# Layer norm of x and the splits of the attention's weights: moved from a stage of their own into the projection phases

### What does this kernel compute?

```python
def _layernorm(x, axis=-1, eps=1e-05):
    m = jnp.mean(x, axis=axis, keepdims=True)
    v = jnp.var(x, axis=axis, keepdims=True)
    return (x - m) / jnp.sqrt(v + eps)
...
    q = (x @ Wq).reshape(B, N, H, D).transpose(0, 2, 1, 3)
    kv = (context @ Wkv).reshape(B, M, 2, H, D).transpose(2, 0, 3, 1, 4)
    k, v = (kv[0], kv[1])
    attn = jnp.einsum('bhnd,bhmd->bhnm', q, k) * SCALE
    attn = jnp.where(mask[:, None, :, :], attn, -jnp.inf)
    attn = jax.nn.softmax(attn, axis=-1)
    out = jnp.einsum('bhnm,bhmd->bhnd', attn, v)
    out = out.transpose(0, 2, 1, 3).reshape(B, N, C)
    return out @ Wo
...
x = x + _L0_xattn_ref(_layernorm(x, axis=-1), ctx_1024, mask_BxSxS2_bf1, L0_xattn_Wq, L0_xattn_Wkv, L0_xattn_Wo)
x = x + _L0_ffn_ref(_layernorm(x, axis=-1), ...)
```

### What does the change do?

`prepare` is gone. In the first iteration of each batch (`it % HALVES == 0`), the two chunks of x come as rows into their raw buffer, VectorE takes their moments and normalises them in place, TensorE transposes them into four PSUM banks, ScalarE copies them back into the same raw buffer, and SP stores them to `xnT` for the second iteration of the batch. The orders on TensorE, ScalarE and VectorE in those phases are written out anew. The weights of the first half of the heads are split at the start of `attend` and stored; those of the second half are split by GpSimd in twelve pieces between the attention blocks of iteration 0, in the way in which the heavy weights already were, which move to other blocks. The last iteration no longer prefetches for one that doesn't come.

```diff
-def prepare(nc, x, wq, wkv, ctxT, xnT, w_split, first_w, first_raw, consts):
...
-PIECES = 8
-PIECE_EVERY = BLOCKS // PIECES
+W_PIECES, HEAVY_PIECES = 3 * KT, 2 * D * FH // (P * PW)
+LAST_W_PIECE = W_PIECES - 1
+PIECES_AT = [tuple(range(W_PIECES)) + (13, 15)]
+PIECES_AT += [tuple(range(0, BLOCKS, 2)) + (BLOCKS - 1,)] * 6
+PIECES_AT += [tuple(range(0, BLOCKS, 2))]
+def piece_at(it, j):
+    return sum(len(at) for at in PIECES_AT[:it]) + PIECES_AT[it].index(j)
...
-def attend(nc, ctxT, mask, xnT, w_split, first_w, raw_0, attT, r_row, w1_heavy, w2_heavy, w1_split, w2_split,
-           consts):
-    ident = consts["ident"]
+def attend(nc, x, wq, wkv, ctxT, mask, xnT, w_split, attT, r_row, w1_heavy, w2_heavy, w1_split, w2_split, consts):
...
-        whi, wlo = first_w
+        whi, wlo = (sb(n, [P, KT, 3, HC], F32R) for n in ("b_whi", "b_wlo"))
+        raw_0 = sb("b_raw_0", [P, KT, CH])
+        stats, mv = sb("b_stats", [P, 4, 6]), sb("b_mv", [P, 4, 2])
+        sd, rstd = sb("b_sd", [P, 4]), sb("b_rstd", [P, 4])
         mask_in = sb("b_mask_in", [P, NT, M], U8)
+        with ExitStack() as weighing:
+            w_in = sb("b_w_in", [P, KT, 3, HC], F32, weighing)
...
+        def of_rows(it, c):
+            return it % HALVES == 0 and not ORDER[c][0]
+        def nth_of_rows(it, c):
+            return it // HALVES * X_CHUNKS + ORDER[c][1]
         def chunk_hi(act, it, c, pieces):
             for n in pieces:
+                if of_rows(it, c):
+                    act.wait_ge(x_copied, nth_of_rows(it, c) * KT + n + 1)
...
+                    if c == 5 and it % HALVES == 0:
+                        sp.wait_ge(xn_stored, 16 * (it // HALVES * X_CHUNKS + 1))
+                    if c == 0 and it:
+                        sp.wait_ge(xn_stored, 16 * X_CHUNKS * ((it - 1) // HALVES + 1))
                 of_context, n = ORDER[c]
-                if of_context:
+                if of_rows(it, c):
+                    src = x_rows[b * N + n * CH:b * N + (n + 1) * CH, :].rearrange("(t p) d -> p t d", p=P)
+                elif of_context:
...
+            def store_normed(b, it, c):
+                n = ORDER[c][1]
+                sp.wait_ge(x_copied, (nth_of_rows(it, c) + 1) * KT)
+                sp.dma_start(rows_by_tile(xnT[:, b * N + n * CH:b * N + (n + 1) * CH], KT),
+                             raws[RAW_SLOT[c]][:, :, :]).then_inc(xn_stored, 16)
+            def load_raw_weights(n):
+                w = (wq[:, 0:HC], wkv[:, 0:HC], wkv[:, D:D + HC])[n]
+                sp.dma_start(w_in[:, :, n, :], rows_by_tile(w, KT)).then_inc(w_raw[n], 16)
+            def store_weights(half):
+                for weights, part in ((whi, 0), (wlo, 1)):
+                    sp.dma_start(w_split[half, part], f32(weights[:, :, :, :].rearrange("p k a n -> p (k a n)"))
+                                 ).then_inc(w_stored, 16)
...
+            load_raw_weights(1)
+            load_chunk(0, 0, 0)
+            load_raw_weights(2)
+            load_chunk(0, 0, 2)
+            load_raw_weights(0)
+            load_chunk(0, 0, 3)
+            load_chunk(0, 0, 1)
+            sp.wait_ge(w_is_lo, 3)
+            store_weights(0)
             for it in range(B * HALVES):
                 b, half = it // HALVES, it % HALVES
-                next_b = (it + 1) // HALVES % B
+                next_b = (it + 1) // HALVES
                 for nt in range(NT):
                     load_mask(b, it, 0, nt)
-                for c in range(2, CHUNKS):
+                for c in range(2 if it else 4, CHUNKS):
+                    if c == 5 and half == 0:
+                        store_normed(b, it, 2)
                     load_chunk(b, it, c)
+                if half == 0:
+                    store_normed(b, it, 4)
                 for j in range(BLOCKS):
-                    if j % PIECE_EVERY == 0:
-                        if j:
-                            store_piece(it, j // PIECE_EVERY - 1)
-                        load_piece(it, j // PIECE_EVERY)
+                    if j in PIECES_AT[it]:
+                        if piece_at(it, j):
+                            store_piece(piece_at(it, j) - 1)
+                        load_piece(piece_at(it, j))
...
+                    if j == 2 and it < B * HALVES - 1:
                         load_chunk(next_b, it + 1, 0)
                         wait_alone(sp, passed, tile_done, 4 + it * TILES + TILES)
-                        load_weights(1 - half)
+                        sp.wait_ge(w_stored, 32)
+                        if it:
+                            load_weights(1 - half)
+                    if j == LAST_W_PIECE + 2 and it == 0:
+                        sp.wait_ge(piece_stored, 16 + 32 * W_PIECES)
+                        load_weights(1)
...
+                if it == 0:
+                    pool.wait_ge(w_is_lo, 3)
...
+                    if j in PIECES_AT[it]:
+                        split_piece(piece_at(it, j))
...
+            def weight_hi(n):
+                act.wait_ge(w_raw[n], 16)
+                act.activation(whi[:, :, n, :], w_in[:, :, n, :], ACT.Copy).then_inc(w_is_hi, 1)
+            def deviation(it, c):
+                act.wait_ge(mv_done, nth_of_rows(it, c) + 1)
+                act.activation(sd[:, :], mv[:, :, 1], ACT.Sqrt, bias=eps[:, :]).then_inc(sd_done, 1)
+            def copy_turned(it, c):
+                act.wait_ge(x_turned, nth_of_rows(it, c) + 1)
+                for k in range(KT):
+                    act.activation(raws[RAW_SLOT[c]][:, k, :], ps[:, SB + k, :], ACT.Copy).then_inc(x_copied, 1)
+            weight_hi(1)
             chunk_hi(act, 0, 0, range(KT))
+            weight_hi(2)
+            weight_hi(0)
+            act.wait_ge(eps_ready, 1)
             for it in range(B * HALVES):
-                for c in range(CHUNKS):
-                    if c + 1 < CHUNKS:
-                        chunk_hi(act, it, c + 1, range(KT))
-                    split_hi(act, it, c)
+                if it % HALVES == 0:
+                    chunk_hi(act, it, 1, range(KT))
+                    split_hi(act, it, 0)
+                    deviation(it, 2)
+                    split_hi(act, it, 1, 0, 2)
+                    copy_turned(it, 2)
+                    chunk_hi(act, it, 2, range(KT))
+                    deviation(it, 4)
+                    split_hi(act, it, 1, 2, 4)
+                    chunk_hi(act, it, 3, range(KT))
+                    split_hi(act, it, 2)
+                    copy_turned(it, 4)
+                    for c in range(3, CHUNKS):
+                        if c + 1 < CHUNKS:
+                            chunk_hi(act, it, c + 1, range(KT))
+                        split_hi(act, it, c)
...
+            def weight_lo(n, nth):
+                dve.wait_ge(w_is_hi, nth)
+                dve.tensor_tensor(wlo[:, :, n, :], w_in[:, :, n, :], f32(whi[:, :, n, :]),
+                                  ALU.subtract).then_inc(w_is_lo, 1)
+            def moments(it, c):
+                rows, nth = raws[RAW_SLOT[c]], nth_of_rows(it, c)
+                dve.wait_ge(raw_loaded[RAW_SLOT[c]], loads_of(it, c))
+                for t in range(4):
+                    last = dve.bn_stats(out=stats[:, t, :], in_=rows[:, t, :])
+                last.then_inc(stats_done, 1)
+                dve.wait_ge(stats_done, nth + 1)
+                if nth:
+                    dve.wait_ge(normed, nth)
+                    dve.wait_ge(sd_done, nth)
+                for t in range(4):
+                    last = dve.bn_aggr(out=mv[:, t, :], in_=stats[:, t, :])
+                last.then_inc(mv_done, 1)
+            def normalise(it, c):
+                rows, nth = raws[RAW_SLOT[c]], nth_of_rows(it, c)
+                dve.wait_ge(sd_done, nth + 1)
+                dve.reciprocal(rstd[:, :], sd[:, :]).then_inc(rstd_done, 1)
+                dve.wait_ge(rstd_done, nth + 1)
+                for t in range(4):
+                    last = dve.tensor_scalar(rows[:, t, :], rows[:, t, :], mv[:, t, 0:1], rstd[:, t:t + 1],
+                                             ALU.subtract, ALU.mult)
+                last.then_inc(normed, 1)
+            weight_lo(1, 1)
             chunk_lo(dve, 0, 0, range(KT))
+            weight_lo(2, 2)
+            weight_lo(0, 3)
             for it in range(B * HALVES):
-                for c in range(CHUNKS - 1):
-                    chunk_lo(dve, it, c + 1, range(KT))
-                    split_lo(dve, it, c)
+                if it % HALVES == 0:
+                    chunk_lo(dve, it, 1, range(KT))
+                    moments(it, 2)
+                    split_lo(dve, it, 0)
+                    normalise(it, 2)
+                    moments(it, 4)
+                    split_lo(dve, it, 1, 0, 2)
+                    chunk_lo(dve, it, 2, range(KT))
+                    split_lo(dve, it, 1, 2, 4)
+                    normalise(it, 4)
+                    for c in range(2, CHUNKS - 1):
+                        chunk_lo(dve, it, c + 1, range(KT))
```

(144 more changed lines are left out.)

4 lines of the change are left out of this document (removed).

### What did one profiled run look like?

How to read it: one execution, slowest core, us unless ns; L and a number is a source line. 1 busy time by engine, 2 the same in 40 slices (tenths; PEclk the granted TensorE clock), 3 DMA queues, 4 the chain that set the end, 5 groups by cost and what they waited for, 6 DMA issues and landing times. The chain is left out here.

```text
span 2684.0 us, 43324 instructions
## 1 busy us (share of the span) xinstructions
PE 2487.8 (93%) x15584; PEld 2201.2 (82%) x15584; DVE 2010.8 (75%) x3843; ACT 1760.5 (66%) x3166; POOL 566.0 (21%) x691
## 2 busy tenths in 40 slices
PE   2699999999999999999999999999986788799998
PEld 2689989988998998899889889988975567688886
DVE  5589979978997997899799789978975686552222
ACT  3478958877885887788688778867874653111110
POOL 0013212321231132123113202321420012240110
PEclk7799999999999999999999999999998889899999
DMA  8402122130312323031322212232227556410100
GB/s 321 177 27 93 36 100 91 46 117 13 99 43 101 89 46 109 19 101 40 107 81 52 70 57 100 41 108 78 49 49 250 207 182 212 131 49 15 48 32 16
DMA packets 143464, 241.56 MB, mean 90 GB/s; under 512 B 33139, under 2 KB 69523, under 8 KB 138645
## 3 DMA queue, kind: packets, MB, share of 16 engines
q1 hardware_dynamic: 129268, 202.58, 24.1%
q0 software_dynamic: 9136, 21.55, 2.9%
q10 hardware_dynamic: 4848, 14.70, 1.4%
HBM read 177.77 MB, written 61.00 MB: 89 GB/s over the span
## 5 line engine op out<-in xcount | busy, mean ns | idle before, releaser
L633 DVE TENSOR_TENSOR b_ptlo<-b_ps,b_pthi 128x512 fp32r<-128x512 f32 x1024 | 657.9, 682 | 88.8 <-ACT b_pthi L566 76.6
L566 ACT ACTIVATE b_pthi<-b_ps 128x512 fp32r<-128x512 f32 x1024 | 595.8, 598 | 141.7 <-PE b_ps L730 113.3
L730 PE MATMUL b_ps<-ident,b_probs 128*128 128x128 f32 x4096 | 593.3, 273 | 5.7 <-DVE b_ptlo L633 4.3
L745 PE MATMUL b_ps<-b_pthi,b_vs 128*128 128x256 f32 x2048 | 586.2, 312 | 6.0 <-DVE b_ptlo L633 6.0
L555 ACT ACTIVATE b_probs<-b_probs,b_lowest 128x1024 f32<-128x1024 f32 x512 | 585.0, 1143 | 8.2 <-DVE b_lowest L620 8.0
L745 PE MATMUL b_ps<-b_ptlo,b_vs 128*128 128x256 f32 x2048 | 520.8, 280 | 0.0
L730 PEld LDWEIGHTS b_ps<-ident,b_probs 128*128 128x128 f32 x4096 | 473.5, 140 | 46.7 <-DVE b_ptlo L633 10.1
L745 PEld LDWEIGHTS b_ps<-b_pthi,b_vs 128*128 128x128 f32 x2048 | 386.1, 189 | 14.6 <-DVE b_ptlo L633 9.3
L745 PEld LDWEIGHTS b_ps<-b_ptlo,b_vs 128*128 128x128 f32 x2048 | 388.3, 190 | 5.2
L620 DVE CUSTOM_DVE_ANT_0 b_probs<-b_ps,b_mask_add,b_lowest 128x1024 f32<-128x1024 f32 x256 | 327.5, 1279 | 30.3 <-DVE b_lowest L620 28.1
L710 PE MATMUL b_ps<-b_ks,b_qhi 128*128 128x512 f32 x1024 | 329.8, 403 | 8.2 <-DVE b_lowest L620 8.2
(11 more groups left out here) (179 smaller groups left out, 3587.7 us busy)
## 6 DMA issues: line engine op xcount, KB each, us to landing
raw<-ctxT SPq DMA_DIRECT2D x18, 1024.0 KB, 5.6
b_mask_in<-mask SPq DMA_DIRECT2D x64, 256.0 KB, 3.7
b_raw<-ctxT SPq DMA_DIRECT2D x16, 1024.0 KB, 6.9
w_hi_heads<-w_split SPq DMA_DIRECT2D x8, 1536.0 KB, 8.6
w_lo_heads<-w_split SPq DMA_DIRECT2D x8, 1536.0 KB, 12.0
a_xin<-x SPq DMA_DIRECT2D x8, 1024.0 KB, 6.9
xnT<-a_xt ACTq DMA_DIRECT2D x8, 1024.0 KB, 4.2
b_raw<-xnT SPq DMA_DIRECT2D x8, 1024.0 KB, 6.6
```

Of the source, the lines that this page charges most:

```text
L566: act.activation(pthi[:, g % RING, :], ps[:, TB + g % TBANKS, :], ACT.Copy).then_inc(pt_hi, 1)
L633: dve.tensor_tensor(ptlo[:, g % RING, :], ps[:, TB + g % TBANKS, :], f32(pthi[:, g % RING, :]), ALU.subtract).then_inc(pt_lo, 1)
L730: last = pe.transpose(ps[:, TB + g % TBANKS, m * NB + nt * P:m * NB + (nt + 1) * P], probs[:, j % 2 * NT + nt, col:col + P], ident[:, :])
L745: last = pe.matmul(ps[:, OB, 0:NB], vs[:, 2 * d + m, j % HALF, :], pt[:, v % RING, m * NB:(m + 1) * NB], start=(d == 0 and m == 0 and pt i ...
```

### What were the times without the change?

| | |
|---|---|
| median of three runs | 2689.26 us (2688.52 to 2690.1) |
| profiled execution: its time / its span | 2685.69 us / 2684.0 us |
| mean granted TensorE clock | 0.969 of full speed |
| TensorE busy | 2487.8 us (93%) |
| VectorE busy | 2010.8 us (75%) |
| ScalarE busy | 1760.5 us (66%) |
| GpSimd busy | 566.0 us (21%) |
| first matmul of a projection | at 98.8 us |

### Did it help?

Change in run time: -0.83%.

The changed kernel takes 2663.78 us (median of four runs, 2662.19 to 2669.08), against 2688.89 us before in the same comparison: a ratio of 0.9917, 95% interval 0.9902 to 0.9933. It is faster by 0.8%, about 25 us, where 49 us were forecast, and 1.8 us above the range of 2615 to 2662 us. The profiled execution has a span of 2661.7 us (2684.0 before).

A forecast was written before the change was run, and what follows sets the result against it. Bound taken: before the first matmul, a serial chain of loads, statistics, transposes, copies and stores; in the projections, TensorE, with VectorE some 20% spare. 2689.3 - 84 + 38 - 2 gave about 2641 us; predicted 2640, range 2615 to 2662.

The forecast's parts named there:

- The stage in front: Ahead of the attention's first matmul: removing the separate normalisation stage brings that matmul to 15 us, -84 us, all on the path.
- The slow start of TensorE in the first phase: First projection phase: starts on a clock not yet high and on shared loads, covered on average by the 9.5 us a phase.
- The even projection phases: Four of eight projection phases take two chunks each: 4.6 us transposes plus 5 us waiting, about +9.5 us x 4 = +38 us.
- The reason given for the waiting: Those four phases: VectorE filled almost to the brim; TensorE waits 5 us for normalised rows, transposed copies and their splits.
- The step that failed: Whole kernel: the moved normalisation costs time only in four projection phases, +38 us; no term for weight pieces in iteration 0.
- The prefetch left out at the end: Last iteration: it loses its prefetch, -1 to -2 us.

### Why the prediction missed

- **The stage in front.** It was forecast that the first matmul would move from 98.8 to 15 us, -84 us. It moved to 10.6 us, -88.2 us. The step was right, and 4 us too cautious. The slow start of TensorE in the first phase, counted as part of the cost, is no difference between the two kernels: the first four matmuls took 2.04 us in both (four of the same at 16.6 us took 1.08), where the profile grants 0.63 of the clock from 90 to 100 us before and 1.00 from 10 to 12 us after.
- **The even projection phases.** Four phases were to pay 9.5 us each, 38 us in all: 4.6 us of transposes on TensorE and 5 us of waiting. They pay 35.6 us. The transposes cost 3.8 us a phase, and TensorE waits 2.6, 6.6, 5.3 and 6.1 us in the four. The sum came out, though one phase of the kernel before was itself long (58.1 us). The reason given for the waiting did not: VectorE was to be filled almost to the brim, 46 + 11 of about 62 us. The 11 us are right (10.4 more in iteration 2), but the 46 were too high (39.4 to 41.9 us in the kernel before), and in the changed kernel VectorE is busy for 49.8 of the 65.2 us of iteration 2. That the size came so near is partly luck. The waiting comes from in-order queues and late loads more than from a lack of room: with the late issues of chunk 1 cured, VectorE stood idle 5.97 us for the rows of x, with the split that TensorE needed behind them in its queue. Putting that split ahead took the phases from 67.6, 66.4 and 65.7 to 63.1, 62.3 and 62.5 us, and the kernel from 2627 to 2614 us (each beside its own run of the kernel before: ratios of 0.977 and 0.9707).
- **The step that failed: where the cost would fall.** The sum had costs only where the normalisation went. It put at nothing, without a reason, the twelve pieces in which the second half's weights are split during iteration 0, one in each block, and the other weights' pieces that had to move to new blocks for them. The attention of iteration 0 cost 17.7 us more and the odd projection phases 16.7 us, 34.4 us together.
- **The main cause of the smaller gain.** SP, the queue that issues loads and stores, stored the last piece ahead of the masks and the reciprocals of a block, and for that it waited until GpSimd had split the piece, which GpSimd did only after it had received the reciprocals of the block before. With a piece in every block this closes a ring of 13.7 us a block, where the attention needs 11.4 us. GpSimd waited 75.5 us for reciprocals in the attention of iteration 0, VectorE 11.7 us for masks, TensorE 11.6 us for VectorE, and the part took 200.8 us in place of 183.1. With the weight pieces left out it took 182.4 us, and with all pieces kept but put at the end of SP's round 182.7 us. So the place of the wait costs the time, not the work.
- **The odd phases** lose by the same order in SP's round. The phase of iteration 1 (63.1 us, 54.1 before) follows the ring directly and took 52.8 us with the weight pieces left out. Those of iterations 3, 5 and 7 stayed at 58.9, 55.8 and 57.7 us in that run: before them it is the heavy weights' pieces, of which the change puts one at block 15 right behind that of block 14. SP comes late to the end of an iteration and issues the reciprocals' 1 KB row and chunk 1 of the context (1 MB) within 0.6 us of each other; chunk 1 then takes 8.7 us to land and not 6.6 as before (the start of iteration 5), and TensorE waits for its splits. The pieces at the end of SP's round put 5.4 us between the two, and chunk 1 landed in 5.6 us; the four odd phases went from 234.6 to 211.7 us in sum, by more than the 16.7 us that they had lost. So the order of SP's round is shown to cost them that time. The rival, that masks and other chunks issued at 4 us of the phase share the DMA engines with chunk 1, fell: with them held back until chunk 1 had landed, it still landed at 8.3 to 10.1 us. What holds chunk 1 up on the way is not shown. A piece right ahead isn't needed for it: with the last piece moved from block 15 to block 13 but the row 2.1 and 3.1 us ahead, chunk 1 took 9.2 and 7.0 us at the starts of iterations 4 and 5. It goes with the row's distance: over the starts of iterations 1 to 7 of all eight kernels traced, it took 5.2 to 6.7 us wherever the row was issued 4 us or more ahead (21 loads), and 6.7 to 9.6 us wherever that was 2.3 us or less (34 loads). One of the latter is in the kernel before, at the start of iteration 6 (2.2 us apart, 8.2 us to land), which is its long phase of 58.1 us. The distance was never changed by itself. In iteration 1, chunk 1 was issued 5.3 us late, as SP came out of the ring.
- **The prefetch left out at the end.** -1 to -2 us were forecast; the part behind the attention became 4.8 us shorter. Its first load is issued 16.7 us behind the last attention matmul, not 20.3.
- **The check by parts:** -88.2 + 35.6 + 16.7 + 17.7 + 0.6 - 4.8 = -22.4 us of span, against a forecast of -84 + 38 - 2 = -48. The forecast missed by the 34.4 us of the two places, less 9 us by which the other terms came out better.

With the pieces' stores and loads moved to the end of SP's round the same change gives 2626.9 us, and with the moments (the statistics of x's rows) behind the splits as well 2613.9 us, -2.3% and -2.9% against the kernel before, against -0.8% as it was made.

### What carries over to other kernels?

When work moves off the front into the slack of later stages, price every queue that has to serve it, the issuing queues too: a wait for another engine placed ahead of loads that a third one needs is free while it comes every second block, and becomes the pace when it comes every block. Put a wait for slack work (a store that nobody waits for) behind the urgent issues of the round. In an in-order engine, put work on data that has still to land behind the work that the bound engine waits for, and look at the landing time of the load, not only at busy shares.

### What did the hardware show?

- A 1 MB load issued 0.6 us behind a store of 1 KB in 8-byte pieces moved almost nothing at first. From the stretches at the start of iteration 5 of the changed kernel (start:end, length, busy us of PE, PEld, DVE, ACT and POOL, granted clock, DMA share, GB/s; the load was issued at 1259.18):

```profile
1260.00:1262.00 2.00, 2.00 (x6) 1.51 (x6) 0.00 (x0) 0.00 (x0) 0.72 (x1) 0.50 0.83 27
1262.00:1264.00 2.00, 2.00 (x9) 1.59 (x8) 0.00 (x0) 0.00 (x0) 0.00 (x0) 0.81 0.64 59
1264.00:1266.00 2.00, 2.00 (x11) 1.63 (x10) 0.00 (x0) 0.00 (x0) 0.00 (x0) 1.00 0.91 342
```

  The DMA engines count as busy (0.83 and 0.64 of the time) at 27 and 59 GB/s, then go to 342 GB/s. In the kernel with the pieces at the end of SP's round, 5.4 us lie between store and load (issued at 1225.93), and the rate is 335 GB/s from 1228 to 1230 us:

```profile
1226.00:1228.00 2.00, 1.93 (x9) 1.61 (x9) 0.00 (x0) 0.76 (x2) 0.73 (x1) 1.00 0.38 69
1228.00:1230.00 2.00, 2.00 (x10) 1.66 (x9) 0.00 (x0) 0.00 (x0) 0.00 (x0) 1.00 1.01 335
```

  The row itself took 3.9 us to land. The Trainium skill, "DMA: Bandwidth & Descriptors", section "Anatomy of one DMA — SWDGE (gpsimd) path", puts most of the fixed cost of about 2 us of a DMA that GpSimd issues down to the confirmation of its last write, heaviest toward HBM. The row was issued by SP and took 3.9 us; on what it spent them, no run here shows. Nor is it shown why the load behind it is slow.
- In the same stretch the granted clock is 0.50, the lower of its two levels (1.2 GHz), after TensorE had been idle in part at the end of the iteration (busy for 1.53 of the 3.0 us from 1256.2), and full again at 1264 us. It shows no cost of its own there, as TensorE stands another 2.1 us for VectorE's splits, until 1274.0 us.
